# Two query projection steps behind the first scores of a cross attention

## What was changed

The last two projection steps, with the splits of key and value head 3, are woven into the list of units: step 10 behind the scores and the exponential of unit 0, step 11 and the two splits behind those of unit 1. The first two query splits move forward, behind projection steps 4 and 7. The positions in the later lists rise by 4, for the four steps that now stand in the list of units. The buffer of the probabilities moves from `wts`, where query weights lie, to `att`; the high part of every second pair of units moves to the first half of `wxqlow_b`.

```diff
+        "queries": [2, 4, 4, 4],
-        "queries0": [8, 27, 44, 58, 83, 95, 110],
+        "queries0": [12, 31, 48, 62, 87, 99, 114],
...
+    queries = []
     for n in range(NQ):
-        s += [("xq", n)] + ([("wqsplit", n + 2)] if n + 2 < NQ else [])
+        queries += [("xq", n)] + ([("wqsplit", n + 2)] if n + 2 < NQ else [])
         if n % QC == QC - 1:
-            s += [("ksplit", 0, n // QC), ("vsplit", 0, n // QC)]
-        if n >= NQ - 2:
-            s.append(("qsplit", 0, n - (NQ - 2)))
+            queries += [("ksplit", 0, n // QC), ("vsplit", 0, n // QC)]
+        if n in (QC + 1, 2 * QC + 1):
+            queries.append(("qsplit", 0, n // QC - 1))
+    last_two = queries.index(("xq", NQ - 2))
+    s += queries[:last_two]
...
+    cross = weave(cross, queries[last_two:], AFTER["queries"])
     cross = weave(cross, [("qsplit",) + divmod(n, XKV) for n in range(2, TB * XKV + 1)], AFTER["queries0"])
...
-        xprob = wts[:, 0:6 * KB].rearrange("p (i k) -> p i k", i=2)
+        xprob = att[:, 8 * KB:14 * KB].rearrange("p (i k) -> p i k", i=2)
...
-                        (chigh_r[:, 8 * KB:14 * KB], xlow_r[:, 0:6 * KB])))
+                        (wxqlow_b[:, 0:6 * KB], xlow_r[:, 0:6 * KB])))
```

More of the change, by code:

```diff
@@ L86 @@
         "batch1x": [2, 2, 5, 6, 13, 13, 17, 18],
[2 rows of a table removed]
-        "outputs": [32, 50, 64, 81, 81, 83, 87, 101, 115, 136, 152, 154, 154, 156, 156, 162, 165, 166, 166, 167,
-        172, 179, 179, 180, 185, 190, 207, 224, 225, 228, 244, 258, 273, 278, 278, 278, 278, 278, 278, 278, 278, 278,
-        278, 278, 278, 278, 278, 278],
+        "queries": [2, 4, 4, 4],
+        "queries0": [12, 31, 48, 62, 87, 99, 114],
+        "queries1": [84, 140, 141, 141, 153, 155, 162, 173, 178, 178, 183, 190, 201, 223, 230],
+        "outputs": [36, 54, 68, 85, 85, 87, 91, 105, 119, 140, 156, 158, 158, 160, 160, 166, 169, 170, 170, 171,
+        176, 183, 183, 184, 189, 194, 211, 228, 229, 232, 248, 262, 277, 282, 282, 282, 282, 282, 282, 282, 282, 282,
+        282, 282, 282, 282, 282, 282],
 }
```

## The program it belongs to

```python
hidden = jnp.concatenate([context, latents], axis=1)
q = (latents @ Wq.T).reshape(b, q_len, H, HD)      # H, KV, HD = 16, 4, 96
k = (hidden @ Wk.T).reshape(b, s_len, KV, HD)
v = (hidden @ Wv.T).reshape(b, s_len, KV, HD)
...
scores = jnp.einsum('bkgqd,bksd->bkgqs', q, k) * scale
attn = jax.nn.softmax(scores.astype(jnp.float32), axis=-1).astype(q.dtype)
out = jnp.einsum('bkgqs,bksd->bkgqd', attn, v)
...
return out @ Wo.T
```

## Baseline

| | before |
|---|---|
| time, median of 3 | 719.32 us (719.32 to 719.37) |
| profiled execution, its own time | 719.33 us |
| its span in the profile | 717.5 us |
| PE busy | 642.8 us (90%) |
| DVE busy | 408.7 us (57%) |
| ACT busy | 335.9 us (47%) |
| POOL busy | 162.9 us (23%) |
| chain that ended last | PE 73%, DVE 13%, ACT 8%, issue 4%, DMA 1% |

### One profiled run, no edit

The page is one execution under the profiler, slowest core; times in us unless marked ns, Lnnn a source line. Parts: engine busy times, 40 slices in busy tenths (PEclk is TensorE's granted clock), DMA queues, the critical chain, the costliest instruction groups (busy, mean ns, idle before and its releaser), DMA issues.

```text
span 717.5 us, 11771 instructions
## 1 busy us (share of the span) xinstructions
PE 642.8 (90%) x4644; PEld 484.9 (68%) x4644; DVE 408.7 (57%) x780; ACT 335.9 (47%) x625; POOL 162.9 (23%) x130
## 2 busy tenths in 40 slices
PE   7759889889868898869799999799999999999995
PEld 4538766444556554557579988788778867778862
DVE  1685457542687424564450147766777887778623
ACT  1545542443443424424543446666656754566520
POOL 1007720130000210000010000444354432345411
PEclk9988999999999999989999999899999999999998
DMA  8810030000011302800000700100000000000000
GB/s 267 292 59 2 2 118 2 0 2 0 7 53 41 80 17 88 200 6 2 1 1 1 173 3 1 58 1 2 1 1 1 2 1 16 16 1 2 1 0 31
DMA packets 29943, 27.84 MB, mean 39 GB/s; under 512 B 18368, under 2 KB 20160, under 8 KB 29888
## 3 DMA queue, kind: packets, MB, share of 16 engines
q1 hardware_dynamic: 29888, 27.08, 12.7%
HBM read 26.03 MB, written 1.05 MB: 38 GB/s over the span
## 4 chain that ended last, share of the span: by engine, by line
PE 73%; DVE 13%; ACT 8%; issue 4%; DMA 1%; POOL 0%; SPq 0%; POOLq 0%; ACTq 0%; DVEq 0%
PE psum L1267 14%; PE psum L1539 5%; PE psum L1506 5%; PE psum L1273 4%; PE psum L1274 4%; PE psum L1275 4%; PE psum L1294 3%; PE psum L1341 3%; DVE nmax L814 3%; PE psum L1343 3%; PE psum L1524 3%; PE psum L1334 3%; PE psum L1495 3%; PE psum L1365 2%; PE psum L1496 2%
## 5 line engine op out<-in xcount | busy, mean ns | idle before, releaser
L680 POOL TENSOR_TENSOR wts<-wts,xrden 128x768 f32<-128x768 f32 x64 | 93.9, 1466 | 192.6 <-DVE xrden L973 192.6
L1087 ACT ACTIVATE att<-psum 128x1536 f32<-128x1536 f32 x32 | 46.4, 1449 | 72.7 <-PE psum L1345 72.7
L693 POOL TENSOR_TENSOR stats<-stats,powers 128x1 f32<-128x1 f32 x24 | 16.8, 702 | 261.6 <-DVE stats L712 261.6
L965 DVE TENSOR_REDUCE xnb<-psum 128x1 f32<-128x768 f32 x64 | 61.1, 955 | 23.4 <-PE psum L1497 23.2
L1341 PE MATMUL psum<-att 96*128 96x256 bf16 (+1 forms) x256 | 60.5, 253 | 5.1 <-ACT att L1087 4.1
L1228 ACT ACTIVATE wts<-psum,xnb 128x768 f32<-128x768 f32 x64 | 57.8, 903 | 10.4 <-DVE xnb L965 10.3
L1343 PE MATMUL psum<-npartT,tables 96*128 96x256 bf16 (+1 forms) x256 | 58.6, 250 | 0.0
L1267 PE MATMUL psum<-wts,xT 128*128 128x512 f32 x128 | 56.7, 596 | 0.0
L1506 PE MATMUL psum<-identf,wts 128*128 128x128 f32 x384 | 53.9, 277 | 0.9 <-DVE chigh L982 0.7
L1345 PE MATMUL psum<-tables 128*128 128x128 bf16 x256 | 51.6, 224 | 0.0
L1018 ACT ACTIVATE att<-tmp 128x1536 bf16<-128x1536 f32 (+1 forms) x16 | 20.3, 1267 | 65.9 <-DVE vaug L781 40.4
(11 more groups left out here) (212 smaller groups left out, 1587.0 us busy)
## 6 DMA issues: line engine op xcount, KB each, us to landing
wts<-in_wxq SPq DMA_DIRECT2D x16, 144.0 KB, 2.6
wts<-in_wxo SPq DMA_DIRECT2D x4, 576.0 KB, 8.0
wts<-in_ctx SPq DMA_DIRECT2D x1, 2048.0 KB, 10.2
wts<-in_wo SPq DMA_DIRECT2D x2, 1024.0 KB, 9.6
wts<-in_wf SPq DMA_DIRECT2D x2, 1024.0 KB, 10.1
wts<-in_ctxT SPq DMA_DIRECT2D x1, 2048.0 KB, 7.6
wts<-in_wqkv SPq DMA_DIRECT2D x4, 384.0 KB, 5.6
xT<-in_xT SPq DMA_DIRECT2D x4, 256.0 KB, 5.1
```

The lines of the kernel that those rows point to most:

```text
L680: nc.gpsimd.tensor_tensor(v, v, xrden[:, u % 4:u % 4 + 1].to_broadcast([P, KEYS]), ALU.mult).then_inc(xnorm_ready, 1)
L965: V.tensor_reduce(xnb[:, u % 4:u % 4 + 1], ps[:, 0:KEYS], AX.X, ALU.max, negate=True).then_inc(xnb_ready, 1)
```

## Timing with the edit

Change in run time: -0.45%.

| | before | after |
|---|---|---|
| time, median | 718.64 us (16 runs beside those of after) | 714.92 us (16 runs, 713.13 to 718.61) |
| ratio to before | | 0.9955, 95% interval 0.9938 to 0.9972 |
| profiled execution, its own time | 719.33 us | 716.64 us |
| its span in the profile | 717.5 us | 714.9 us |
| PE busy | 642.8 us (90%) | 638.3 us (89%) |

The ratio stands for 3.2 us of 718.64 (2.0 to 4.5), the medians for 3.7. Single executions of one kernel lie 5 us and more apart, so what happened is read from the stretch that the change touches.

The account below looks back on a forecast made before the run. TensorE was taken as the bound, busy without a break at full clock from 463 us. Stall and half clock, 7.0 us, less new stalls of 2.6 us, leave 4.4 us won, for 715.0 us, range 713.2 to 717.9.

Parts of the forecast that it names:

- a microsecond won at the start of the cross attention comes off the end: From 463 us on TensorE is busy without a break at full clock, so time taken from it earlier should come off the end.
- 7.0 us were to be won: After the scores of units 0 and 1: 3.66 us of TensorE idling, plus some 3.3 us for half clock behind it.
- new waits of 1.9 us ahead of the second unit's transposes and 0.7 us ahead of the third's: TensorE stalls ahead of unit 1's and unit 2's transposes while DVE catches up: 1.9 and 0.7 us, together 2.6 us.
- the terms named: From projection 11's end: DVE 1.9 us evacuation and waiting, 0.95 + 0.75 splits, 0.95 maximum; TensorE about 2.8 us against it.
- 4.4 us were forecast: Unit 2's transposes, which began at 462.32, begin near 457.9: 7.0 - 2.6 = 4.4 us won.
- the clock should hold: Around the new stalls the clock stays full, since a 10 us stretch with TensorE busy 8.18 us kept 1.00.
- strongest way to miss: The new stalls lie close together and the clock falls to half, giving back 3.3 us, which ends at 718.3 us.

## Looking back

### Why the prediction was right

(A unit is one head's attention for 128 query rows.)

The main cause: TensorE has the last two projection steps to do while the first two softmaxes are made, so it no longer stands still for 3.66 us at once ahead of the third unit's scores, and the clock, which was half for the next 6.7 us of work, stayed at full speed in both traces of the change. From the first projection step to the fourth unit's transposes the kernel took 46.1 us instead of 49.6, and from there to the end 252.3 us against 252.4. With the two projection steps put back in front and all else as in the change, the stretch took 50.4 us and the whole time was 1.0011 of before (0.9987 to 1.0035), against 0.9955 (0.9938 to 0.9972) for the change: the place of these steps is what counts. The moved buffers alone gave 0.9995 (0.9972 to 1.0017), and the earlier query splits with the buffers 0.9977 (0.9953 to 1.0001) and 0.6 us of the stretch.

- That a microsecond won at the start of the cross attention comes off the end, as TensorE is busy behind it without a break: right in what follows from it, 3.5 us of the stretch being 3.6 us to the end. TensorE does wait behind it, up to 1.4 us at once, but the same in both kernels.
- That 7.0 us were to be won, 3.66 of waiting and 3.3 of half clock: right. In every kernel run the stretch is 42.3 to 42.8 us of work at full clock plus its waits plus half of its busy time at half clock. The Trainium skill, page "TensorE: Matmul & The Clock Gate", section "Terms", takes the loss as the throttled time times the share of pulses held back. Here that closes within 0.3 us if only the throttled time in which TensorE was busy is counted; with the two projection steps put back in front the clock was at half for 10.2 us, 8.0 of them busy, and the sum has room for 4.0 us, not for 5.1.
- That new waits of 1.9 us ahead of the second unit's transposes and 0.7 us ahead of the third's would come up, 2.6 us in all: right in kind and place, too small in size. They were 2.07 and 1.44 us. The first came within 0.2 us, by misses that nearly cancel: the terms named (on DVE 1.9 us of evacuation and waiting, then the splits and the maximum, against 2.8 us on TensorE) add up to 1.75; in the trace DVE's were shorter (1.6 us, then 2.4 for the splits and the maximum), and the low part that DVE takes from the first unit's transposes, which wasn't among them, took 0.8 us until TensorE went on. With the key and value split moved on, this wait fell to 0.24 us. The second was mis-sized, and that is the term that failed: the sum left out the third query split, which stands on DVE between the maximum of the fourth unit and the low part of the second unit's transposes and took 1.32 us there. With this split moved on, that wait was gone.
- So 4.4 us were forecast, 3.5 us were found on the stretch, and the ratio of the times stands for 3.2 us (2.0 to 4.5). The absolute time, 715.0 forecast and 714.92 measured, is closer than the reasons deserve, as the kernel before ran at 718.64 beside it and not at 719.32.
- That the clock should hold: right in both traces, but the reason isn't borne out, and part of it is luck. The prediction pointed to a stretch in which TensorE was busy 8.18 us of 10 at full clock. The change was busy only 6.49 us of the 10 from 450 to 460 and kept the clock. With the third query split moved on, TensorE did the same work with the same first wait of 2.06 us, and in that execution the clock fell 1.3 us behind it, for 3.4 us, before the two kernels differ on TensorE. So the fall that the prediction named as its strongest way to miss may come in the order of the change too, though no trace of it shows one. On average the clock held better than before: the mean granted clock of an execution was 0.977 with the change, 0.973 before and 0.9705 with the two projection steps put back in front. What decides which wait costs the clock, and how often, is left open.

Since the waits went only from 3.66 to 3.51 us, the gain in the traces is the clock. It would be wrong to say that the projections hid the softmax: they hid the first part, and the splits that were moved along with them made a new wait behind it.

### What to carry to other kernels

Independent matmuls belong behind the first scores of an attention, where the softmax isn't in flow yet; but look at what travels with them on the other engines, since a split on DVE ahead of the next maximum gives the wait back. Account for a stretch as work at full clock plus waits plus half the busy time at half clock: here that closed within 0.3 us for every kernel, and showed an execution in which 1.4 us less of waiting was lost again to the clock. Before a clock seen in one trace is put down to the order of the work, look whether another execution of the same work keeps it.

### What the runs showed of the hardware

The clock didn't follow the length of the waits. With the projection steps put back in front it fell to half behind waits of 1.03 and 0.43 us, while the transposes ran, and stayed there for 10.2 us. With the third query split moved on it fell 1.3 us behind a wait of 2.06 us, for 3.4 us. With the change it didn't fall around waits of 2.07 and 1.4 us, in two executions. In the three traces with one long wait it fell in the last 0.2 us of the wait, while TensorE still stood still; after 3.06 us TensorE then worked at half for 3.4 us, after 3.66 and 3.67 us for 6.7 us.

A query split took 0.68 us on DVE while POOL was idle, and 1.32 us beside the normalisation of 1.47 us on POOL:

```profile
451.73 0.68 DVE L956 TENSOR_TENSOR chigh<-vaug,chigh 96x512 fp32r<-96x512 f32 x1
```

```profile
457.02 1.47 POOL L685 TENSOR_TENSOR att<-att,xrden 128x768 f32<-128x768 f32 x1 [3.89 <-DVE xrden L978]
...
457.71 1.32 DVE L961 TENSOR_TENSOR chigh<-vaug,chigh 96x512 fp32r<-96x512 f32 x1
```

The first line is of before, the others are of after. The split seems to be held up rather than slowed: in all eight traces the one that began under a normalisation took 0.82 to 1.75 us, and ended 0.54 or 0.55 us after that normalisation. A key split took 0.95 us alone, and 1.79 and 1.80 us in the two traces where it began under a normalisation; it ended 0.81 us after it both times. POOL's 1.47 us didn't change. The maximum, which reads PSUM, took 0.93 to 0.96 us in either case. The Trainium skill, "GPSIMD Engine Reference", section "1. Specifications", says that POOL shares its SBUF interfaces with VectorE, with contention for instructions of two SBUF inputs; both splits are such, and the traces agree.
